# Two norms and a feed-forward between two attentions: the first norm two groups ahead of the products, the second one group ahead

## What was changed

The buffers for means, variances and roots are doubled, one set for each norm. The norm is split into its statistics and its application, and the engines' programs are reordered: in the body for group g the first norm and the feed-forward are those of g+2, the second norm and its turn those of g+1. Two groups come after the loop in place of one. The diff, cut to its core:

```diff
@@ -900,8 +884,8 @@
     xf = sb("xf", [P, GT, D])
     x2T = sb("x2T", [P, GC])
     st = sb("stb", [P, GT, 6])
-    mv = sb("mvb", [P, GT, 2])
-    sv = sb("svb", [P, 3, GT])
+    mv = sb("mvb", [P, 2, GT, 2])
+    sv = sb("svb", [P, 2, 3, GT])
     rot = sb("rot", [P, 2, 2, GC])
     full = sb("full", [P, 2, GC])
     part = sb("part", [P, 2, PARTS, GC])
@@ -935,7 +919,7 @@
     eps_added = sem("eps_added_b")
     power, eps = sb("power_b", [P, GT]), sb("eps_b", [P, GT])
     dve_step = sem("dve_step_b")
-    STEPS = 4
+    AHEAD, STEPS = 6, 4
 
     tables = [(cos1[:, :], io["cos1"]), (sin1[:, :], io["sin1"])]
     block = ctx.enter_context(nc.Block())
@@ -964,26 +948,34 @@
         pool.memset(power[:, :], -0.5).then_inc(ones_done, 1)
         pool.memset(eps[:, :], EPS).then_inc(ones_done, 1)
         pool.wait_ge(ones_done, 4)
-        def deviation(k):
+        def deviation(n, which):
+
+            k = 2 * n + which
             pool.wait_ge(var_done, k + 1)
-            pool_rsqrt(pool, sv[:, 1, :], mv[:, :, 1], eps[:, :], power[:, :], eps_added, k + 1).then_inc(dev_done, 1)
-
-        def group(g, last=False):
-            if not last:
-                deviation(2 * g + 2)
-            for k in range(2):
-                pool.wait_ge(rot_done, 4 * g + 2 * k + 2)
-                pool.wait_ge(lo_done, 2 * g)
-                pool.tensor_tensor(full[:, k, :], rot[:, k, 0, :], rot[:, k, 1, :], ALU.add).then_inc(full_done, 1)
-            if not last:
-                deviation(2 * g + 3)
-
-        deviation(0)
-        deviation(1)
+            pool_rsqrt(pool, sv[:, which, 1, :], mv[:, which, :, 1], eps[:, :], power[:, :], eps_added,
+                       k + 1).then_inc(dev_done, 1)
+
+        def whole(g, k):
+            pool.wait_ge(rot_done, 4 * g + 2 * k + 2)
+            pool.wait_ge(lo_done, 2 * g)
+            pool.tensor_tensor(full[:, k, :], rot[:, k, 0, :], rot[:, k, 1, :], ALU.add).then_inc(full_done, 1)
+
+        def group(g, left=2):
+            whole(g, 0)
+            if left:
+                deviation(g + 1, 1)
+            whole(g, 1)
+            if left > 1:
+                deviation(g + 2, 0)
+
+        deviation(0, 0)
+        deviation(0, 1)
+        deviation(1, 0)
         group(0)
-        with pool.Fori(1, GROUPS - 1) as g:
+        with pool.Fori(1, GROUPS - 2) as g:
             group(g)
-        group(GROUPS - 1, True)
+        group(GROUPS - 2, 1)
+        group(GROUPS - 1, 0)
 
     @block.scalar
     def _(act):
@@ -991,21 +983,31 @@
             act.wait_ge(x1_turned, n + 1)
             act.activation(x1T[:, :], ps[0][:, :], ACT.Copy).then_inc(x1T_done, 1)
 
-        def group(g, last=False):
-            act.wait_ge(x2_turned, g + 1)
+        def copy_x2(n):
+            act.wait_ge(x2_turned, n + 1)
             act.activation(x2T[:, :], ps[2][:, :], ACT.Copy).then_inc(x2T_done, 1)
-            if not last:
-                front(g + 1)
-            for k in range(2):
-                act.wait_ge(full_done, 2 * g + k + 1)
-                act.wait_ge(stored[k], 16 * g)
-                act.activation(part[:, k, 0, :].bitcast(F32R), full[:, k, :], ACT.Copy).then_inc(hi_done, 1)
+
+        def high(g, k):
+            act.wait_ge(full_done, 2 * g + k + 1)
+            act.wait_ge(stored[k], 16 * g)
+            act.activation(part[:, k, 0, :].bitcast(F32R), full[:, k, :], ACT.Copy).then_inc(hi_done, 1)
+
+        def group(g, left=2):
+            high(g, 0)
+            if left:
+                copy_x2(g + 1)
+            high(g, 1)
+            if left > 1:
+                front(g + 2)
 
         front(0)
+        copy_x2(0)
+        front(1)
         group(0)
-        with act.Fori(1, GROUPS - 1) as g:
+        with act.Fori(1, GROUPS - 2) as g:
             group(g)
-        group(GROUPS - 1, True)
+        group(GROUPS - 2, 1)
+        group(GROUPS - 1, 0)
 
     @block.tensor
     def _(pe):
@@ -1026,11 +1028,13 @@
                 mm = pe.matmul(ps[1][:, k * P:(k + 1) * P], x1T[:, k * P:(k + 1) * P], ternT[:, :], start=True, stop=True)
             mm.then_inc(ffn_done, 1)
 
-        def group(g, last=False):
-            pe.wait_ge(x2_done, g + 1)
+        def turn_x2(n):
+            pe.wait_ge(x2_done, n + 1)
             for k in range(GT):
                 mm = pe.transpose(ps[2][:, k * P:(k + 1) * P], xb[:, k, :], ident[:, :])
             mm.then_inc(x2_turned, 1)
+
+        def group(g, left=2):
             pe.wait_ge(x2T_done, g + 1)
             pe.wait_ge(rot_done, 4 * g)
             for k in range(4):
@@ -1039,14 +1043,19 @@
             for k in range(GT):
                 mm = pe.matmul(ps[3][:, k * P:(k + 1) * P], x2T[:, k * P:(k + 1) * P], wv[:, :], start=True, stop=True)
             mm.then_inc(v_done, 1)
-            if not last:
-                front(g + 1)
+            if left:
+                turn_x2(g + 1)
+            if left > 1:
+                front(g + 2)
 
         front(0)
+        turn_x2(0)
+        front(1)
         group(0)
-        with pe.Fori(1, GROUPS - 1) as g:
+        with pe.Fori(1, GROUPS - 2) as g:
             group(g)
-        group(GROUPS - 1, True)
+        group(GROUPS - 2, 1)
+        group(GROUPS - 1, 0)
 
     @block.vector
     def _(dve):
@@ -1065,59 +1074,99 @@
         dve.wait_ge(tern_turned, 1)
         dve.tensor_copy(ternT[:, :], ps[1][:, 0:D]).then_inc(ternT_done, 1)
 
-        def first_norm(n, own):
+        def statistics(which, src, own):
+            for k in range(GT):
+                last = dve.bn_stats(st[:, k, :], src[:, k, :])
+            own.wait(own.done(last))
+            dve.memset(sv[:, which, 2, 0:1], 0.0)
+            for k in range(GT):
+                last = dve.bn_aggr(mv[:, which, k, :], st[:, k, :])
+            last.then_inc(var_done, 1)
+
+        def first_stats(n, own):
             own.wait(own.done(dve.tensor_tensor(xa[:, :, :], res[:, bass.ds(n * GT, GT), :],
                                                 bout[:, :].unsqueeze(1).to_broadcast([P, GT, D]), ALU.add)))
-            layernorm(own, xa, lambda k: x1[:, k, :], st, mv, sv[:, 1, :], sv[:, 2, :],
-                      var_done, dev_done, 2 * n + 1).then_inc(x1_done, 1)
-
-        def second_norm(n, own):
+            statistics(0, xa, own)
+
+        def first_apply(n):
+            dve.wait_ge(dev_done, 2 * n + 1)
+            for k in range(GT):
+                last = dve.tensor_scalar(x1[:, k, :], xa[:, k, :], mv[:, 0, k, 0:1], sv[:, 0, 1, k:k + 1],
+                                         ALU.subtract, ALU.mult)
+            last.then_inc(x1_done, 1)
+
+        def second_stats(n, own):
             dve.wait_ge(ffn_done, n + 1)
             dve.wait_ge(x1_done, n + 1)
             own.wait(own.done(dve.tensor_tensor(xf[:, :, :], ps[1][:, :].rearrange("p (k d) -> p k d", k=GT),
                                                 x1[:, :, :], ALU.add)))
+            statistics(1, xf, own)
+
+        def second_apply(n):
+            dve.wait_ge(dev_done, 2 * n + 2)
             dve.wait_ge(x2_turned, n)
-            layernorm(own, xf, lambda k: xb[:, k, :], st, mv, sv[:, 1, :], sv[:, 2, :],
-                      var_done, dev_done, 2 * n + 2).then_inc(x2_done, 1)
-            assert own.n == STEPS, own.n
+            for k in range(GT):
+                last = dve.tensor_scalar(xb[:, k, :], xf[:, k, :], mv[:, 1, k, 0:1], sv[:, 1, 1, k:k + 1],
+                                         ALU.subtract, ALU.mult)
+            last.then_inc(x2_done, 1)
 
         def keep(n):
             dve.wait_ge(x2_done, n + 1)
             dve.tensor_copy(x2[:, bass.ds(n * GT, GT), :], xb[:, :, :])
 
-        def group(g, last=False):
-            own = Tally(dve, dve_step, (g + 1) * STEPS)
-            if not last:
-                first_norm(g + 1, own)
+        def rotated(g, k):
             half = bass.ds(g % 2 * GC, GC)
-            for k in range(2):
-                for c, table in enumerate((cos1, sin1)):
-                    dve.wait_ge(qk_done, 4 * g + 2 * k + c + 1)
-                    dve.wait_ge(full_done, 2 * g)
-                    dve.scalar_tensor_tensor(rot[:, k, c, :], ps[4 + 2 * k + c][:, :], bqk[:, 2 * k + c:2 * k + c + 1],
-                                             table[:, half], ALU.add, ALU.mult).then_inc(rot_done, 1)
+            for c, table in enumerate((cos1, sin1)):
+                dve.wait_ge(qk_done, 4 * g + 2 * k + c + 1)
+                dve.wait_ge(full_done, 2 * g)
+                dve.scalar_tensor_tensor(rot[:, k, c, :], ps[4 + 2 * k + c][:, :], bqk[:, 2 * k + c:2 * k + c + 1],
+                                         table[:, half], ALU.add, ALU.mult).then_inc(rot_done, 1)
+
+        def values(g):
             dve.wait_ge(v_done, g + 1)
             dve.tensor_tensor(v1[:, bass.ds(g * GT, GT), :, 0:D1],
                               ps[3][:, :].rearrange("p (k h d) -> p k h d", k=GT, h=H1),
```

(36 more changed lines are left out.)

## The computation

```python
x = _layernorm(x + _L0_attn_ref(x, ...))
x = _layernorm(x + _L0_ffn_ref(x, L0_ffn_weight))    # x @ (ternary weight * scale).T
# _L1_attn_ref begins with
q = split(x @ Wq + bq)
k = split(x @ Wk + bk)
v = split(x @ Wv + bv)
q = _rope(q)                                         # q * cos + swapped(q) * sin
k = _rope(k)
...
# then the second attention, its norm, and a mixture of 8 experts with its norm
```

## Baseline

| | us |
|---|---|
| time before, median of 3 runs | 2490.01 (2489.42 to 2490.44) |
| the profiled execution's own time | 2488.17 |
| its span | 2486.4 |
| TensorE busy in the span | 2142.9 (86%) |
| VectorE busy | 1741.1 (70%) |
| ScalarE busy | 1272.5 (51%) |
| GpSimd busy | 1057.1 (43%) |
| first transpose of a group's second norm (L1032), first group | at 1312.61 |
| the same, last group | at 1419.43 |
| first norm applied in the first group (L875) | ends at 1303.98, its turn begins at 1304.13 |
| copy of a group into x2 (L1086), mean of eight | 0.42 |

### Profiler output for the unedited kernel

One profiled execution on the slowest core, in us unless ns is written; L12 is line 12 of the kernel. 1 busy time (PEld: TensorE's weight loads), 2 busy tenths in 40 slices (PEclk: granted clock), 3 DMA queues, 4 the chain that ended last, 5 costly groups with the idle time before them and its releaser, 6 DMA issues. The chain is left out here.

```text
span 2486.4 us, 49941 instructions
## 1 busy us (share of the span) xinstructions
PE 2142.9 (86%) x15146; PEld 1446.4 (58%) x15146; DVE 1741.1 (70%) x4280; ACT 1272.5 (51%) x2668; POOL 1057.1 (43%) x1578
## 2 busy tenths in 40 slices
PE   3999999999999999999976559999999999996486
PEld 2777878778778788787753323333333333325354
DVE  3666766666666666676646668999998999935375
ACT  1555555555555555555531105676676676771143
POOL 3766666667666666676643311000000000004586
PEclk9999999999999999999976758999999999996599
DMA  4010110110101101111011141211211211003221
GB/s 131 25 47 24 45 46 23 46 41 27 46 23 46 46 23 46 37 31 46 23 61 51 67 69 30 30 19 25 29 19 22 33 19 19 1 1 128 68 62 42
DMA packets 102920, 100.43 MB, mean 40 GB/s; under 512 B 48309, under 2 KB 89144, under 8 KB 102176
## 3 DMA queue, kind: packets, MB, share of 16 engines
q1 hardware_dynamic: 98160, 87.60, 14.2%
q0 software_dynamic: 4656, 11.49, 1.5%
HBM read 48.53 MB, written 50.46 MB: 40 GB/s over the span
## 5 line engine op out<-in xcount | busy, mean ns | idle before, releaser
L1484 DVE TENSOR_REDUCE cmax<-ps_q 128x1 f32<-128x512 f32 x1024 | 640.1, 681 | 71.5 <-PE ps_q L1372 71.2
L1336 ACT ACTIVATE pT<-ps_t 128x1024 f32<-128x1024 f32 x512 | 495.9, 1023 | 291.1 <-PE ps_t L1389 291.1
L479 ACT ACTIVATE pr<-ps_s,nmax 128x320 f32<-128x320 f32 x512 | 265.1, 523 | 415.1 <-DVE nmax L768 414.2
L1372 PE MATMUL ps_q<-ka,qa 62*128 62x512 f32 x1024 | 396.7, 494 | 53.9 <-DMA ka<-parts_dram 26.8
L1372 PEld LDWEIGHTS ps_q<-ka,qa 62*128 62x128 f32 x1024 | 165.3, 191 | 390.5 <-DVE cmax L1484 329.0
L597 POOL TENSOR_SCALAR pr<-pr,prec 128x320 f32<-128x320 f32 x512 | 314.2, 625 | 0.0
L354 PE MATMUL ps_s<-KT,qT 128*128 (+1 forms) x2048 | 307.6, 276 | 0.0
L354 PEld LDWEIGHTS ps_s<-KT,qT 128*128 128x128 f32 x2048 | 282.9, 192 | 19.5 <-issue 13.0
L1304 POOL COPY vg<-v 128x36 f32<-128x36 f32 (+1 forms) x128 | 20.8, 218 | 624.0 <-PE ps_o L1400 623.7
L557 POOL TENSOR_TENSOR spare<-spare 128x1 f32<-128x1 f32 x321 | 104.9, 327 | 418.6 <-DVE prec L773 416.0
L1400 PE MATMUL ps_o<-pT,vg 128*32 128x512 f32 x2048 | 274.3, 608 | 0.5 <-ACT pT L1336 0.3
(11 more groups left out here) (245 smaller groups left out, 3405.2 us busy)
## 6 DMA issues: line engine op xcount, KB each, us to landing
rows_dram<-blank SPq DMA_DIRECT2D x32, 1032.0 KB, 5.6
gV<-gk_dram SPq DMA_DIRECT2D x66, 128.0 KB, 2.9
parts_dram<-part SPq DMA_DIRECT2D x16, 512.0 KB, 3.0
qa<-parts_dram SPq DMA_DIRECT2D x128, 64.0 KB
ka<-parts_dram SPq DMA_DIRECT2D x128, 64.0 KB
w<-in_w SPq DMA_DIRECT2D x2, 2048.0 KB, 10.3
xT<-in_xT SPq DMA_DIRECT2D x34, 64.0 KB, 4.7
b<-in_b SPq DMA_DIRECT2D x1, 2048.0 KB, 17.3
```

Source lines behind the costliest of these rows:

```text
L479: e = act.activation(pr[:, p % 2, a * KEYS:(a + 1) * KEYS], ps_s[p % 2][:, a, 0:KEYS], ACT.Exp, bias=nmax[:, p % 2, a:a + 1], scale=1.0, a ...
L1336: act.activation(pT[:, step % 2, 2 * k:2 * k + 2, :], ps_t[k][:, :, :], ACT.Exp, scale=SCALE1).then_inc(t_exp, 1)
L1372: pe.matmul(ps_q[bank(s, (kind, c))][:, :], qa[r, hg, a // 2, k * P:(k + 1) * P], ka[r, hg, a // 2, h * 512:(h + 1) * 512], start=True, st ...
L1484: dve.tensor_reduce(cmax[:, a, k, h:h + 1], ps_q[bank(s, (kind, c))][:, :], AX.X, ALU.max, negate=True).then_inc(unit_read, 1)
```

## A guess before measuring

The prediction took VectorE to set the pace in the stage between the attentions. Six groups +14 us, the start about +7 and the last two groups about -4 were given as about +16 us: 2506 us, 2493 to 2513 eight times in ten.

## Timing with the edit

Slower: a run takes 0.94% more time than it did.

| | before | after |
|---|---|---|
| time, median of 4 runs, us | 2490.23 (2489.42 to 2490.96) | 2513.61 (2512.16 to 2515.12) |
| ratio after to before, 95% interval | | 1.0094 (1.0077 to 1.0112) |
| the profiled execution's own time, us | 2488.17 | 2512.71 |
| the stage, from VectorE's first instruction in it to the end of its last, us | 135.88 (1296.06 to 1431.94) | 159.49 (1297.73 to 1457.22) |
| one looped group, us | 15.26 | 18.62 |

The change makes the kernel 23.4 us slower. The stage is 23.6 us longer in the trace, so the loss lies inside it. The group of after is taken from TensorE's turns (transposes) of the first norm, from the one at 1338.14, just ahead of the loop, to the fifth after it at 1431.24: (1431.24 - 1338.14) / 5.

A forecast was written before the change was run, and what follows sets the result against it.

The forecast's parts named there:

- The main cause: On TensorE, the front of group g+2 stands before g+1's products and needs a first norm VectorE finishes almost last in group g.
- The direction and the chain: Slower (chance 0.78): in each looped group, new idle time of 5.3 us from first norm's turn through feed-forward to first product.
- The clock: TensorE, idle some 4.3 us before the first norm's turn, runs at the lower clock: 3.85 us from turn to feed-forward's end.
- The change covers all three waits: VectorE's waits for both norms' roots and the feed-forward, about 4.0 us in each looped group, are all hidden behind other work.
- old waits: VectorE's waits in a looped group before the change: 2.8 us for roots, some 1.2 for the feed-forward, about 4.0 together.
- +14 for six groups: Six groups at +2.3 us each: 6.3 us of new idle time in place of 4.0.
- +7 for the start: At the stage's start the first product now also waits for the front of group 1: about 7 us more.
- -4 for the last two groups: The last two groups of the stage give back about 4 us.
- The wait between the first two rotations: In each group, VectorE awaits the second product between its first two rotations: about 1 us of new idle time.
- The other side: TensorE keeps the upper clock, new idle time about 3.1 us a group, kernel 2484 us; faster by over 0.2% given 0.09.

## Afterwards

### Why the prediction was right in its cause and too low in its time

**The main cause.** The kernel became 23.4 us slower (2490.23 to 2513.61 us) because TensorE, which works in program order, was given the turn (transposes) and feed-forward of group g+2, its front, ahead of the products of group g+1. Those products had their input early (in one group ScalarE's copy for them ended at 1352.28 and they began at 1359.91), but now stand behind a first norm that VectorE finishes almost last in its group. In the loop, the first rotation waits 5.2 to 5.6 us for the chain turn, copy, feed-forward, first product; all rotations together waited 5.0 us before and 43.9 after. With VectorE's and GpSimd's programs kept as changed, and only that front moved, on TensorE and in ScalarE's copies, to stand between the first two and the last two products of a group, the kernel took 2483.52 us, 4.3 less than the kernel before measured beside it (2487.86; ratio 0.9976, 0.9966 to 0.9986). With the front behind all four products it took 2502.14 us, against 2489.09: the rotations then waited 2.7 us in all, but the feed-forward's addition 32.1 in place of 4.0.

**The direction and the chain: right.** The prediction said that VectorE would wait some 5.3 us in each looped group for that chain. The six groups behind one another showed 5.22, 5.60, 5.29, 5.60, 5.31 and 5.34 us, 5.39 in the mean.

**The clock: right in the loop as changed.** It was argued that TensorE would be idle for about 4.3 us before the turn, and would run it at the lower level. The idle time was 4.60 to 4.86 us, the four transposes took 1.11 to 1.12 us and the eight passes of the feed-forward 2.07 to 2.08, at a granted clock of 0.50 in the group looked at (1356.2 to 1359.9 us), the lower level. In the loop of the kernel before the same work ran at a granted clock of 1.00, the upper level:

```profile
1350.92 0.60 PE L1022 MATMUL psb<-ident_mid,x 128*128 128x128 f32 x4
...
1352.20 1.16 PE L1026 MATMUL psb<-ternT,x1T 128*128 128x128 f32 x8 [0.69 <-ACT x1T L992]
```

With added products to fill TensorE's idle time the kernel took 2503.84 us, 14.8 above the kernel before in place of 23.4. In three of its six groups the whole front ran at the upper level (0.66 and 1.16 us), and the first rotation still waited 3.4 us; in the other three the feed-forward took 1.86 to 2.02 us and the rotation waited 4.8 to 5.0. So the clock is a part of the price, and the order costs time without it.

**"The change covers all three waits": this step failed.** It said that the rotations would hide the second norm's root, the split's subtraction the first's, and that all 4.0 us of a group's old waits would go. The second root was hidden, and so was the feed-forward. But for the first root, VectorE still waited 0.90 us a group, and the second norm's application grew from 1.11 to 2.08 us in seven groups. The two engines slow each other where the new order lays them side by side, as these rows of the changed kernel's timeline and of its instructions on that tile (shortest, median and longest ns) show:

```profile
1348.36 1.26 POOL L961 TENSOR_TENSOR full<-rot 128x512 f32<-128x512 f32 x1
1348.39 2.08 DVE L1109 TENSOR_SCALAR xb<-xf,mvb,svb 128x128 f32<-128x128 f32 x4
...
1352.91 1.26 DVE L1135 TENSOR_TENSOR part<-full,part 128x512 f32<-128x512 f32 x2
1353.07 0.56 POOL L65 TENSOR_TENSOR svb<-mvb,eps_b 128x4 f32<-128x4 f32 x1 [3.45 <-DVE mvb L1083]
1353.70 1.33 POOL L67 TENSOR_TENSOR svb<-svb,power_b 128x4 f32<-128x4 f32 x1
```

```profile
L1109 DVE TENSOR_SCALAR xb<-xf,mvb,svb x32: 331/335/1309, 1313.1 to 1444.4; 128x128 f32<-128x128 f32 x32
```

GpSimd's addition (L961) begins 0.03 us before the application (L1109): of the application's four instructions one took up to 1,309 ns where the median is 335. In the other direction, VectorE's subtraction (L1135) runs while GpSimd makes the root (L65, L67): these took 0.56 and 1.33 us, where the kernel before had 0.20 and 1.01 in the mean:

```profile
L65 POOL TENSOR_TENSOR svb<-mvb,eps_b 128x4 f32<-128x4 f32 x16 | 3.2, 201 | 64.3 <-DVE mvb L871 64.3
...
L67 POOL TENSOR_TENSOR svb<-svb,power_b 128x4 f32<-128x4 f32 x16 | 16.2, 1012 | 1.2
```

These two lengthenings, 0.36 and 0.32 us, make 0.68 of the 0.90. The other 0.22 would have stayed without them: the root took 1.40 us from the end of the statistics before, and the subtraction, which ends 1.18 us after them (1352.99 to 1354.17), is too short to cover it. That GpSimd stretches the application is shown: with its addition held back until the application was done, the application took 1.11 us again. The gain went mostly to the next two-operand instruction that VectorE began under the addition, the one that adds the output bias, which took 0.68 us in the changed kernel and 1.52 there; the kernel took 2511.58 us, 22.5 above the one before, so no gain is clear of the spread of the runs. That the subtraction lengthens the root is read from the overlap and was not tried by itself.

The Trainium skill, page "SBUF — State Buffer", section "Who interferes with whom", states that VectorE and GpSimd share one pair of ports, that a tensor_scalar can run in a two-port mode, in which it competes with GpSimd for that pair, that an instruction with two inputs in SBUF competes with a GpSimd instruction that reads SBUF, and that the one that issues second is blocked until the first is through. These traces agree: the one that began second took longer, 1.31 us against 0.34, and the delay moved to the bias addition, which has two inputs in SBUF, when the application was taken out of the way. That the application runs in such a two-port mode is read from no row. The norm's statistics, with one input in SBUF, ran beside GpSimd's first addition in the loop (from 1345.70 us, the addition from 1345.23) and kept a mean of 281 ns, 280 before.

**The sum: the terms of the six groups and of the last two were mis-sized.** Forecast +16 us (its terms, +14 for six groups, +7 for the start and -4 for the last two groups, make 17), measured +23.4. Measured from the start of the stage to the first rotation of the first group, from there to that of the seventh, and from there to the end of the stage, the start cost 5.9 us, the six groups 18.9, and the last two gave back 1.1. In the six groups, what the sum left out comes to 5.8 us for the stretched application (six times 0.97) and 5.4 for the first root (six times 0.90, of which 4.1 is the root's lengthening). The wait between the first two rotations was put at 1 us a group; it was 0.73 to 0.95 in three of six and none in the others, about 0.4 in the mean, which takes back some 3.6. The old waits that went were also larger than 4.0 us a group: 25.7 us in these six steps of the kernel before, 4.3 a group, which takes back another 1.7. That leaves 5.9 where 4.9 is missing; the remaining 1 us, and why the last two groups gave back so little, stay open. As a ledger of the whole stage on VectorE: rotations' waits +38.9 us, the application +6.8, roots -12.1, the feed-forward -9.2, the values' and low parts' waits about -0.2; that is +24.2, against 23.6 in the stage's length.

**The other side.** The prediction's rival was that TensorE would keep the upper clock by itself, with some 3.1 us of new idle time a group, and end the kernel at 2484 us. It did not come about. Where added products held the upper level the wait was indeed 3.4 us, but if all six groups had waited no longer than that, the kernel with the added products would, by my estimate, still have taken 2499 us (2503.84 less three times 1.5), as the stretched application and the first root's wait remain. The kernel with the front between the products ended at 2483.52 us by another way: its whole front ran at the upper level in two of the seven groups behind the first, and in the others all or part of it at the lower.

### What to carry to other kernels

Work that is moved ahead on one engine must not be placed, in another in-order engine's program, in front of work that is ready earlier: ask of each instruction what it newly stands behind, and price that chain to the waiting engine. When a wait is to be hidden behind other work, look at which two engines will then run side by side; VectorE and GpSimd on SBUF operands may give the time back. A wait that is removed can show up at the next dependency unless the order there is mended as well: with the front behind all products the kernel was still 13.1 us slower than before, and with the front where its input had just come ready 4.3 us faster.

### What the hardware showed that was not expected

A VectorE instruction of 0.34 us took up to 1.31 us beside a GpSimd addition of 1.26 us, and GpSimd's power instruction of 1.01 us took 1.33 beside a VectorE subtraction. In both cases the instruction that began second was the one that took longer. Held back, the same addition stretched another VectorE instruction from 0.68 to 1.52 us.

TensorE's clock differed between groups that did the same work. In the kernel with added products, the four transposes took 0.65 to 0.66 us, the upper level, in each of six groups after 1.62 to 1.63 us of idle time. The feed-forward that followed after a wait of 0.69 us took 1.16 us in three of the groups and 1.86 to 2.02 us in the three between them, where 1.16 is the upper level's and 2.07 the lower's. What decided between them these runs do not show.
